# A PSUM bank for each of the four output product tiles of the second attention

**Trace summary.** The page is one execution under the profiler, slowest core; times in us unless marked ns, Lnnn a source line. Parts: engine busy times, 40 slices in busy tenths (PEclk is TensorE's granted clock), DMA queues, the critical chain, the costliest instruction groups (busy, mean ns, idle before and its releaser), DMA issues. The chain is left out here.

```text
span 2733.1 us, 40736 instructions
## 1 busy us (share of the span) xinstructions
PE 2065.8 (76%) x15066; PEld 1323.1 (48%) x15066; DVE 1731.3 (63%) x4843; ACT 1026.3 (38%) x2059; POOL 374.1 (14%) x362
## 2 busy tenths in 40 slices
PE   3677767773588888888888888888888888366672
PEld 1233323331466666666666666666666665222220
DVE  6555555556486887776867776877767766521124
ACT  1443435251244444444443444443444444011112
POOL 1010000100010110110110110110111100034453
PEclk9676867676799999999999999999999999578896
DMA  4011121012121121121111321111221100779997
GB/s 141 1 58 58 47 54 47 16 47 81 55 65 45 48 64 58 51 90 32 45 57 40 103 71 48 48 63 32 72 70 36 59 9 11 281 238 307 293 267 228
DMA packets 66554, 234.90 MB, mean 86 GB/s; under 512 B 10496, under 2 KB 19840, under 8 KB 55488
## 3 DMA queue, kind: packets, MB, share of 16 engines
q1 hardware_dynamic: 40464, 163.49, 16.5%
q0 software_dynamic: 13024, 41.49, 7.7%
q10 hardware_dynamic: 12880, 27.41, 3.2%
HBM read 212.04 MB, written 42.88 MB: 93 GB/s over the span
## 5 line engine op out<-in xcount | busy, mean ns | idle before, releaser
L476 ACT ACTIVATE region<-ps 128x512 f32<-128x512 f32 (+3 forms) x408 | 238.9, 602 | 522.1 <-PE ps L986 330.4
L927 PE MATMUL ps<-heavy 128*128 128x256 f16 (+1 forms) x4096 | 368.6, 247 | 44.2 <-issue 22.3
L927 PEld LDWEIGHTS ps<-heavy 128*128 128x128 f16 x4096 | 321.2, 98 | 128.5 <-issue 55.9
L955 PE MATMUL ps<-region 128*128 128x512 f32 (+1 forms) x1024 | 340.0, 459 | 27.5 <-ACT region L603 25.9
L411 POOL TENSOR_TENSOR region<-region,mhalf 128x10 f32<-128x10 f32 (+1 forms) x80 | 149.7, 1871 | 1322.8 <-DVE region L1419 1322.8
L617 ACT ACTIVATE region<-ps,region 128x512 f32<-128x512 f32 x256 | 178.2, 696 | 253.3 <-DVE region L1476 252.8
L999 PEld LDWEIGHTS ps<-region 128*128 128x128 f32 x2048 | 254.3, 194 | 38.7 <-issue 30.3
L999 PE MATMUL ps<-region 128*128 128x128 f32 x2048 | 271.3, 279 | 0.5 <-DVE region L1497 0.4
L592 ACT ACTIVATE region<-ps,region 128x128 f32<-128x128 f32 x512 | 189.6, 471 | 75.9 <-DVE region L1447 75.9
L1476 DVE TENSOR_REDUCE region<-ps 128x1 f32<-128x512 f32 x256 | 175.2, 685 | 65.2 <-PE ps L955 65.2
L710 PE MATMUL ps<-region 32*128 32x384 f16 (+3 forms) x1536 | 137.0, 384 | 103.0 <-DVE region L1306 88.9
(11 more groups left out here) (238 smaller groups left out, 3175.1 us busy)
## 6 DMA issues: line engine op xcount, KB each, us to landing
heavy<-wbd SPq DMA_DIRECT2D x32, 1536.0 KB, 6.7
heavy<-in_w1v1T SPq DMA_DIRECT2D x32, 1536.0 KB, 10.3
heavy<-in_wprojT POOLq DMA_DIRECT2D x32, 512.0 KB, 5.0
region<-in_w2a ACTq DMA_DIRECT2D x29, 512.0 KB, 5.6
wbd<-heavy SPq DMA_DIRECT2D x8, 1536.0 KB, 7.7
region<-in_wkvxT SPq DMA_DIRECT2D x16, 512.0 KB, 3.9
region<-in_w2b ACTq DMA_DIRECT2D x29, 256.0 KB, 6.8
heavy<-in_wbT POOLq DMA_DIRECT2D x4, 1536.0 KB, 11.2
```

The lines of the kernel that those rows point to most:

```text
L476: nc.scalar.activation(out, in_, ACT.Copy, scale=scale).then_inc(done, 1)
L927: last = mm(out, xq[:, f // G % 2, q, k, blk], wb[:, f % 2, part, k, c:c + w], start=(n == 0), stop=(n == 7))
L955: return mm(out, uf[:, q, blk], keys, start=True, stop=True)
```

**Timings so far.**

| | before |
|---|---|
| median of 3 runs | 2737.95 us (2735.54 to 2741.18) |
| profiled execution, its own time | 2734.92 us |
| its span | 2733.1 us |
| mean granted TensorE clock | 0.884 |
| TensorE busy | 2065.8 us (76%) |
| VectorE busy | 1731.3 us (63%) |
| ScalarE busy | 1026.3 us (38%) |

**Reference program.**

```python
core = _gqa(q, k, v).reshape(b, s, nh * d)           # 16 heads of 128, 8 groups
xout = _gqa(qx, kx, vx).reshape(b, s, nh * d)        # against the context
cat = jnp.concatenate([core, xout], axis=-1)
catq = _div_clamp_fp8(cat, proj_smooth)
out = jnp.einsum('bsi,oi->bso', catq, wproj) * (proj_in_scale * proj_w_scale)
x = _layernorm(x + out)                              # then a mixture of experts
```

**Modification.** Tile `j` of the output product goes into bank `OUT_BANKS[j]`, that is 0, 1, 2 and 4. The two waits between the tiles are gone. Bank 4 is next written by the transposes of the context's weights in the following group (`turned_x`), which now wait for the four additions of the group before.

```diff
+OUT_BANKS = (0, 1, 2, 4)
...
                         pe.wait_ge(s["ptB_ok"], it * NS)
+                        pe.wait_ge(s["pr_ok"], it * J)
                         pe.wait_ge(s["xn_ok"], it + 1)
...
                 for j in range(J):
-                    if j >= 2:
-                        pe.wait_ge(s["pr_ok"], it * J + j - 1)
                     for n in range(NY):
-                        last = mm(bank[j % 2][:], cat[:, n, j * P:(j + 1) * P], wproj[:, it % 2, n * D:(n + 1) * D],
+                        last = mm(bank[OUT_BANKS[j]][:], cat[:, n, j * P:(j + 1) * P], wproj[:, it % 2, n * D:(n + 1) * D],
                                   start=(n == 0), stop=(n == NY - 1))
                     last.then_inc(s["pr_ps"], 1)
...
                 for j in range(J):
                     dve.wait_ge(s["pr_ps"], it * J + j + 1)
-                    v.scalar_tensor_tensor(out=xs[b % 3][:, j, :], in0=bank[j % 2][:], scalar=cproj[:, 0:1], in1=xs[b % 3][:, j, :],
+                    v.scalar_tensor_tensor(out=xs[b % 3][:, j, :], in0=bank[OUT_BANKS[j]][:], scalar=cproj[:, 0:1], in1=xs[b % 3][:, j, :],
                                            op0=ALU.mult, op1=ALU.add).then_inc(s["pr_ok"], 1)
```

**Predicted.** VectorE was taken to set the time at each group's end; 20.3 us idle ahead of the additions plus 4 us behind, 24 us at most, less 5 us, saves 19 us: 2738 to 2719 us, range 2709 to 2734 us.

**Outcome.** The edit saved 0.64% of the run time.

| | before | after |
|---|---|---|
| median of 7 runs | 2735.54 us (2729.34 to 2741.18) | 2718.53 us (2709.87 to 2720.96) |
| ratio to before, 95% interval | 1 | 0.9936 [0.9922, 0.9951] |
| profiled execution, its own time | 2734.92 us | 2714.88 us |
| its span | 2733.1 us | 2713.1 us |
| its mean granted TensorE clock | 0.884 | 0.881 |

What follows compares the result with a forecast made beforehand.

Steps and rivals of the forecast that it cites:

- VectorE's row of additions sets the end of a group: End of each of 32 groups: VectorE sets the time; TensorE's next projections wait until all four additions are done.
- The sum: VectorE's idle time ahead of the additions, 20.3 us, plus 4 us behind them over 32 groups: 24 us saved at most.
- A term with the wrong sign: After the additions: later waits on TensorE take back some of the gain, an unsplit part of 5 us taken off.
- the 5 us: Taken off the 24 us: tile 2 still late where matmuls run slowly, and later waits on TensorE take some back.
- the start of the first addition does not move: At a group's end VectorE comes late to the first addition, so its start stays where it was.
- The rival: Ahead of the projections TensorE's clock falls; first sixteen take twice 1.91 us, about 2778 us; slower by over 0.2%: 0.07.

**Why the prediction was right, and where its sizes were off.**

The change gives each of the four output tiles of a group its own bank, so that TensorE need not wait for VectorE's additions between tiles. It saved 17.0 us (2735.54 to 2718.53); 19 us, down to 2719 us, had been forecast, within 2709 to 2734 us.

**The cause.** TensorE's two waits made VectorE's four additions late, and everything behind them in the group. With the waits put back and the four banks kept, the kernel took 2731.06 us beside 2729.1 us for the kernel before, a ratio of 0.9999 [0.9984, 1.0014]. So it is the waits, and not the choice of banks. That VectorE's row of additions sets the end of a group, as forecast, shows where TensorE keeps its full clock: with spare transposes in two of its pauses, put into both kernels, no group runs slowly. There 16 of 31 groups are shorter by 0.9 us after the change, just what the additions and the gap behind them lose, while TensorE's pauses lose only 0.5 us (1.04 to 0.52). A run with three banks does not separate the two: VectorE's row is nearly as short (2.80 us in a group) and TensorE's waits are nearly as short (5.6 us in all beside 5.2 us with four banks and 28.2 us before). It took 11.3 us less than the kernel before beside it, between the whole gain and half of it.

**First size: what a group gains.** The sum counted VectorE's idle time, 20.3 us in front of the additions and some 4 us behind them, 0.76 us in a group, 24 us at most. At full clock a group gains 0.91 us: the time from the first addition to the next row maxima falls from 3.66 to 2.75 us. Of this, 0.47 us was idle time ahead of the third tile and about 0.15 us idle time ahead of the row maxima, as counted. The other 0.29 us was not in the sum. Two additions of 0.75 us each took 1.61 us, so 0.11 us lay between them, too short for the sums of idle times. And additions that wait for nothing start about 0.66 us apart, though one lasts 0.74 us, so four of them take 2.72 us. (Of the 20.3 us, 2.05 us lay ahead of the first addition of the very last group, where the change removes no wait.) With both kernels at full clock the additions and the gap behind them lose 28.4 us over all groups, and the time falls by 32.4 us.

**A term with the wrong sign.** Part of the 5 us was taken off because later waits on TensorE would take some back. They gave some more: in 14 groups TensorE computes a product with the context right behind the next scores, comes to it earlier, and VectorE's wait for it falls from 5.3 to 1.9 us (at full clock from 5.2 us to nothing). With three banks this wait stays at 5.3 us: here it is TensorE's own delay that costs time.

**Second size: what is taken back.** The 5 us taken off for groups with slow matmuls were too few. In the profile after, 11 of 31 groups ran the opening (the next group's first scores) and the output product behind it at least partly at the lower clock (granted 0.54 over four microseconds of one of them, against 1.00 in a fast group); in the one before 6 ran the opening slowly. In such a group after the change the later tiles are not ready in time, so the additions take 3.62 to 4.89 us rather than 2.75 us, and the opening ahead of them comes about 2 us late. The forecast that the start of the first addition does not move thus held at full clock (VectorE waits 3.70 us for the opening in both kernels) and failed where the clock fell. Spare transposes in TensorE's two pauses ahead of the opening, in which it waits for ScalarE, shortened them from 1.10 and 0.87 us to 0.45 and 0.43 us, took away every slow opening and brought the change to 2682.39 us, the kernel before to 2714.82 us. Of the 32.4 us between those two, the change by itself keeps 17.0 us (in another set of runs), so about 15 us are taken back. In the profiled executions it is 20.6 us: with the spare transposes, openings and additions together take 36.6 us less in the change and 16.0 us less in the kernel before. That the forecast of 19 us came out so close is luck: the gain was sized too small and what is taken back too small as well, and the two nearly cancel.

**The rival.** The forecast's way to a slower kernel was that the clock falls in the longer pause ahead of the projections. The first sixteen projections take 1.91 us in each of the 30 groups that have them, before and after, so they did not slow down. The pause is 0.52 us at most, and in the 14 groups with the context product there is none. With that pause filled by spare transposes, 13 of 31 openings were still slow. The clock fell more often, but at the opening, and it took back part of the gain rather than all of it.

**What stays open.** Why the clock falls in more groups after the change. Single profiles show it only roughly, with 6 slow openings before, 9 with the waits put back, 11 with the change and 11 with three banks. The mean granted clock shows it over all runs, with some overlap: 0.875 to 0.881 in 7 runs of the change and 0.875 to 0.882 in 10 with three banks, against 0.880 to 0.888 in 19 of the kernel before and 0.881 to 0.889 in 10 with the waits put back. The pauses of 1.10 and 0.87 us ahead of the opening are found in both kernels, and with spare work in them no opening was slow in either; what differs may be where they fall in time, and no run here isolates that, nor whether it was the shorter pause or the added work that helped. The two profiled spans differ by 20.0 us. The additions with 18.2 us less, the openings with 10.4 us more and the context product with 3.4 us less make 11.2 us of that; 3.6 us more lie behind the last group (397.2 us before, 393.6 us after), in parts that the change does not touch, and 5.2 us were not assigned.

The Trainium skill, in "TensorE: Matmul & The Clock Gate", section "What's actually happening", says that TensorE's clock has two states, 1.2 and 2.4 GHz, and that recent activity decides between them; the trace agrees, with 0.54 in a slow stretch behind the two pauses and 1.00 over the groups with spare work in them. In "Perfetto Trace Analysis", section "Matmuls" under "Optimizing Tensor Performance", it advises to rotate independent groups of matmuls through different PSUM banks so that the evacuation of one overlaps the next; the trace agrees, with 0.91 us gained in a group at full clock.

**What to carry to other kernels.**

A bank that is written again too soon costs mainly the time by which its reader comes late, not the time by which the writer waits: add banks until the reader runs without a gap, and count the closer row of the reader's instructions along with its idle time. Here a third bank closed the row nearly as far (2.80 us against 2.75 us); the fourth also let TensorE reach the context product earlier, for which VectorE waited 5.3 us in all. Before and after such a change, look at the granted clock where the writer goes on: if it ran at the lower level there, part of the gain is lost. Then the two remedies belong together. The banks alone gave 17.0 us and the spare work in the short pauses alone 14.3 us, but both together 46.7 us (2729.1 to 2682.39). Spare work must stand where nothing is ready behind it: eight transposes ahead of the context product and the projections made the kernel slower than before, 2738.12 beside 2731.28 us.

**What the runs showed of the hardware.**

Behind two pauses of TensorE of about one microsecond each, 1.10 and 0.87 us ahead of the opening, the clock fell to its lower level in 6 to 11 of 31 groups. Ten spare 128x128 transposes, which shortened them to 0.45 and 0.43 us, kept it at 1.00 over the stretch of the groups, worth 14.3 us in the kernel before (2729.1 to 2714.82) and some 36 us in the change (2718.53, in another set of runs, to 2682.39). Four additions of 128x512 from PSUM take 2.72 us in a row, though each is recorded with 0.74 us: VectorE starts one about 0.66 us after the other when nothing has to be waited for.
